# One product's PSUM bank in a four-layer graph network: the bank of the turned rows or the bank of the variances

### Which function is being tuned?

```python
def gcn_conv(x, W, b, src, dst, norm, num_nodes):
    h = x @ W
    msg = h[src] * norm[:, None]
    out = jax.ops.segment_sum(msg, dst, num_segments=num_nodes)
    return out + b
```

### Which lines change?

In the groups of stages C, E and F that have no tick, and in group 24 of each of these stages, the product is written to bank 4 and `mix` reads it there. The turning of the next group's rows into bank 6 then waits for the scan of the group before (`total`) where it waited for its `mix` (`mixed`). The product into bank 4 waits for the units' logarithms of the variances (`std`), which read bank 4, and for the `mix` before.

```diff
+        def apart(i):
+
+            st, g = order[i]
+            return st in "CEF" and (g == n - 1 or not ticks[i])
+
+        def mixing(i):
+
+            return bank[4] if apart(i) else bank[6]
+
...
                 def turn_rows(i, g):
                     pe.wait_ge(s["gs"], i + 1)
-                    if i > n:
+                    if i > n and apart(i - 1):
+                        pe.wait_ge(s["total"], i)
+                    elif i > n:
                         pe.wait_ge(s["mixed"], i - n)
...
                     pe.wait_ge(s["scaled"], i - 2 * n + 1)
-                    pe.matmul(bank[6][:, 0:w], weights[st], scaled[:, 0, 0:w], start=True, stop=True) \
+                    if apart(i):
+                        need(pe, nd.s["std"][2], min(ticks[i].start - 2, UNITS))
+                        need(pe, nd.s["std"][3], min(ticks[i].start - 4, UNITS))
+                        pe.wait_ge(s["mixed"], i - n)
+                    pe.matmul(mixing(i)[:, 0:w], weights[st], scaled[:, 0, 0:w], start=True, stop=True) \
                         .then_inc(s["product"], 1)
...
-                        act.activation(mixed[:, 0, 0:w], bank[6][:, 0:w], ACT.Relu if st in "CE" else ACT.Identity,
+                        act.activation(mixed[:, 0, 0:w], mixing(i)[:, 0:w], ACT.Relu if st in "CE" else ACT.Identity,
                                        bias=C["bias"][:, layer:layer + 1]).then_inc(s["mixed"], 1)
```

### What does the profiler show before the change?

One profiled execution on the slowest core, in us unless ns is written; L12 is line 12 of the kernel. 1 busy time (PEld: TensorE's weight loads), 2 busy tenths in 40 slices (PEclk: granted clock), 3 DMA queues, 4 the chain that ended last, 5 costly groups with the idle time before them and its releaser, 6 DMA issues.

```text
span 2443.7 us, 26381 instructions
## 1 busy us (share of the span) xinstructions
PE 1785.7 (73%) x6414; PEld 872.1 (36%) x6414; DVE 1845.2 (76%) x3016; ACT 1377.4 (56%) x3086; POOL 1781.6 (73%) x1776
## 2 busy tenths in 40 slices
PE   3888888874998588878999878868999788860000
PEld 1333333322444244334444334434444344430000
DVE  6999998746888488986999688886999799960000
ACT  2766676632887365546888655546888666620000
POOL 6777777776777777736777577756777577777776
PEclk9999999986999799978999888988999899975555
DMA  3344443224776354434444356654444455440000
GB/s 71 90 124 129 127 123 97 71 75 132 233 240 216 115 182 128 133 115 107 129 131 130 102 167 188 184 170 115 128 130 129 112 139 136 129 133 22 23 21 20
DMA packets 223229, 302.24 MB, mean 124 GB/s; under 512 B 78896, under 2 KB 85165, under 8 KB 222952
## 3 DMA queue, kind: packets, MB, share of 16 engines
q1 hardware_dynamic: 166632, 249.64, 31.3%
q0 software_dynamic: 56448, 50.92, 11.6%
HBM read 156.13 MB, written 144.91 MB: 123 GB/s over the span
## 4 chain that ended last, share of the span: by engine, by line
DVE 23%; POOL 21%; issue 14%; PE 10%; ACT 6%; DMA 1%; DVEq 0%; POOLq 0%; SPq 0%; ACTq 0%
POOL mn_ring L529 13%; POOL out_dram L1889 8%; DVE node_h L1407 5%; PE bank L1197 5%; DVE mn_total L1581 4%; DVE node_x L1431 2%; DVE node_h L1452 1%; DVE mn_ring L1566 1%; ACT node_square L1326 1%; DVE node_mean L1414 1%; DVE mn_scaled L1597 1%; ACT node_std L1310 1%; PE bank L1206 1%; PE bank L1201 1%; PE bank L1191 1%
## 5 line engine op out<-in xcount | busy, mean ns | idle before, releaser
L529 POOL DMA_INDIRECT mn_ring<-slot_rows,addr_i x980 | 976.8, 997 | 390.4 <-issue 295.5
L1197 PE MATMUL bank<-node_x,center 128*128 128x512 f32 x492 | 250.8, 624 | 97.0 <-DVE node_h L1407 92.7
L1326 ACT ACTIVATE node_square<-bank 128x512 f32<-128x512 f32 x246 | 145.9, 593 | 222.6 <-PE bank L1197 222.6
L1201 PE MATMUL bank<-node_square,mean 128*128 128x512 f32 x492 | 265.5, 622 | 3.4 <-ACT node_std L1305 2.7
L1206 PE MATMUL bank<-node_h,wconv 128*128 128x512 f32 x492 | 266.1, 624 | 0.3 <-DVE mn_sums L1719 0.3
L529 POOL DMA_INDIRECT found<-node_table,look_i x196 | 209.7, 1070 | 74.9 <-issue 62.8
L529 POOL DMA_INDIRECT xin<-in_x_dram,src_i x192 | 195.2, 1017 | 64.3 <-issue 57.6
L529 POOL DMA_INDIRECT xin<-in_x_dram,dst_i x192 | 196.5, 1023 | 58.5 <-issue 58.5
L1889 POOL DMA_INDIRECT out_dram<-keep,scat_i x196 | 193.1, 985 | 62.5 <-issue 62.5
L1211 PE MATMUL bank<-node_act,wconv 128*128 128x512 f32 x442 | 230.9, 605 | 1.9 <-ACT node_act L1320 1.9
L1320 ACT ACTIVATE node_act<-bank,bias 128x512 f32<-128x512 f32 x246 | 170.5, 693 | 86.0 <-PE bank L1206 86.0
(11 more groups left out here) (337 smaller groups left out, 3807.0 us busy)
## 6 DMA issues: line engine op xcount, KB each, us to landing
out_dram<-node_rows SPq DMA_DIRECT2D x98, 256.0 KB, 3.4
mn_rin<-res SPq DMA_DIRECT2D x96, 256.0 KB, 3.6
slot_rows<-node_rows SPq DMA_DIRECT2D x96, 256.0 KB, 2.1
slot_rows<-keep SPq DMA_DIRECT2D x96, 256.0 KB, 2.3
mn_fcol<-f_rows SPq DMA_DIRECT2D x192, 128.0 KB
res<-mn_x SPq DMA_DIRECT2D x72, 256.0 KB, 3.0
node_x_in<-in_x_dram SPq DMA_DIRECT2D x64, 256.0 KB, 3.0
mn_ring<-slot_rows,addr_i POOLq DMA_INDIRECT x980
```

The lines of the kernel that those rows point to most:

```text
L529: return eng.indirect_dma_start(out=dest, out_offset=None, in_=table, in_offset=bass.IndirectOffsetOnAxis(ap=index, axis=0))
L1197: pe.matmul(bank[i][:, :], C["center"][:, :], src, start=True, stop=True).then_inc(s["centered"][i], 1)
L1201: pe.matmul(bank[4][:, :], C["mean"][:, :], nd.square[:, i - 1, :], start=True, stop=True) \
L1326: act.activation(nd.square[:, i - 1, :], bank[i][:, :], ACT.Square).then_inc(s["squared"][i], 1)
```

### What were the times without the change?

| what | us |
|---|---|
| time, median of 3 (2444.05 to 2446.86) | 2444.54 |
| the profiled execution's span | 2443.7 |
| PE (TensorE) busy | 1785.7 |
| DVE (VectorE) busy | 1845.2 |
| ACT (ScalarE) busy | 1377.4 |
| POOL (GpSimd) busy | 1781.6 |
| POOL, gathers into `mn_ring`, 980 of them, mean 997 ns | 976.8 |
| POOL, scattered writes to the output, 196 of them | 193.1 |
| stage C: its last store lands | at 1372.06 |
| stage E: its last store lands | at 1922.62 |
| first scattered write to the output | at 2180.34 |

### What did the forecast say?

At the ends of C and E the chain turn, scan, scale, product, mix, next turn was taken to bound the kernel. Four handovers of 0.85 us give 2444.54 - 3.4 = 2441.1 us, range 2439.2 to 2443.8.

### Did it help?

Run time stayed within half a per cent, down by 0.29%.

| | kernel before | changed kernel |
|---|---|---|
| median of 7 runs, us | 2444.54 | 2439.68 |
| lowest and highest, us | 2443.61, 2446.97 | 2435.55, 2441.89 |
| ratio, 95% interval | | 0.9971 (0.9961 to 0.9981) |
| span of the profiled execution, us | 2443.7 | 2438.9 |

By the ratio the change saves 0.29%, or 7.1 us (4.6 to 9.5: the interval times 2444.5); by the two medians 4.9 us. Measured a second time, with 12 runs against 25, the medians were 2440.99 and 2446.77 us, the ratio 0.9980 (0.9970 to 0.9989), which is 4.9 us (2.7 to 7.3). The kernel is faster, by about 0.2 to 0.3%.

A forecast was written before the change was run, and what follows sets the result against it.

The forecast's parts named there:

- 4 x 0.85 = 3.4 us: Ends of stages C and E: two handovers in each, 0.85 us apiece, forecast to save 3.4 us together.
- a few tenths: Extra gain, in us, if the turn of group 23 also moves into TensorE's full clock; outside the 3.4 us sum.
- The handover: Ends of C and E: the next turn follows the product at once instead of waiting for mix, 0.85 us each.
- Each stage's last store lands some 1.7 us sooner: Ends of C and E: last store some 1.7 us sooner, so the next stage's first gather starts as much sooner.
- Nothing is added on the path: Ends of C and E: new waits on the units' logarithms were met in earlier ticks, and the mix before has ended.
- The gain reaches the end whole: Stage D and the output writes run on GpSimd without gaps, F's start follows its gathers: all 3.4 us kept.
- The feared way to a slower end: Shifted stage D: 30 more of 196 gathers take 1.27 us, not 0.95, adding 9.6 us; 2450.7 us; slower: chance 0.04.
- In F the change brings nothing: Stage F: quiet groups run while GpSimd is busy with last gathers and writes; its 4.0 us of waits concern earlier groups.
- Within 0.2%: Whole kernel: changed time within 0.2% of the time before, chance 0.82; faster by over 0.2% had 0.14.

### Why was the prediction right in its mechanism and too small in its size?

**The main cause, shown.** At the ends of stages C and E the turning of the next group's rows no longer waits until ScalarE's mix has read the product from their bank; a higher clock of TensorE came with it and by the traces brought about a third of the gain. With the other bank but the old wait the kernel took 1.0005 of the time before (0.9996 to 1.0014) and the gap of 0.87 us stood there again, so it is the earlier turn and not the bank. At equal clock the change shortens the time from the scan of group 22 to the issue of the stage's last store from 13.66 to 11.90 us at the full clock (stage E, both kernels with small extra products in TensorE's gaps, here called fillers, that keep its clock up), and from 17.04 to 14.92 us where the clock had fallen ahead of group 22's product (stage C, one execution without the change there and one with it). That is 1.8 and 2.1 us a stage, 3.5 to 4.2 us for the two. The Trainium skill, "PSUM — Partial Sum Buffer", section "Summary: rules for kernel authors", says to write a different bank, or at least a different quadrant, where one is read while a matmul runs. The trace of the changed kernel agrees: mix reads bank 4 from 1359.64 us on while the turn, begun at 1359.39, writes bank 6, and neither waits for the other. In this handover all runs kept to that, so none shows what happens otherwise.

**The step that failed: "4 x 0.85 = 3.4 us" as the whole sum.** The prediction counted two handovers from product to turn in each of two stages, took the idle time ahead of a turn for the value of each, and left "a few tenths" for the clock. The traces put the whole at 6.0 us; two terms were off.

- *The handover* is worth more than the idle time ahead of the turn. Counted from product start to turn start it went from 2.00 to 0.96 us at the full clock and from 2.95 to 1.87 us at the fallen one, 1.04 and 1.08 us, not 0.85. Mix started 0.04 us behind the product's end as the trace gives it, but the turn 0.16 to 0.21 us ahead of it (that end is modelled, so only the starts are measured). At the full clock 0.3 us a stage is lost again, as ScalarE is still taking group 23's rows when the last product ends (mix started 1.05 us after that product's start, without the change 0.74).
- *The clock* was the large miss. Counted from the scan of group 22 to the next stage's first gather, the 8 ends of C and E that were traced without the earlier turn there and without fillers took 18.41 us in the mean (18.03 to 18.98); in all of them the clock was low from group 23's turn on, or sooner. With the change it stayed full to the last product in 3 of 6 (14.09, 14.78 and 14.80 us) and fell on the way or before in the other 3 (15.82, 16.21 and 16.88); the mean is 15.43 us. So an end costs 2.98 us less, two of them 6.0 us, where equal clocks give 3.5 to 4.2. About 2 us of the gain (1.8 to 2.5) come from the clock, by so few ends. The clock of whole executions bears it out: 0.8825 in the mean of 12 runs with the change, 0.8798 in 25 without. That the clock follows what TensorE does is shown by the fillers: put into the kernel before, they gained 3.9 us (0.9984, 0.9974 to 0.9994), and its two ends went to 16.17 us, with product and turn in one bank as before. The Trainium skill, "TensorE: Matmul & The Clock Gate", section "What's actually happening", says that the clock is set by how busy the engine has been recently; the fillers' traces agree, with a mean granted clock of 1.00 over the products and turns of three of their four ends and 0.83 in the fourth. That the shorter gaps are what keeps it up in the changed kernel without fillers is only argued, and in three of six ends they did not suffice.

6.0 us lies inside both intervals of the whole change (4.6 to 9.5, and 2.7 to 7.3). The 3.4 us lie inside the second only.

**"Each stage's last store lands some 1.7 us sooner."** Too even. Relative to the scan of group 22, the gather that waits for it came between 1.2 and 3.9 us sooner than in the trace before, by the clock of the execution.

**"Nothing is added on the path"** by the product's new waits on the units' logarithms: right. The wait ahead of group 22's product was 2.75 us before and 2.81 and 2.75 after, ended by VectorE's scaling in each.

**"The gain reaches the end whole" through stage D: compatible with the times, not shown piece by piece.** Two ends that cost 6.0 us less stand beside 7.1 and 4.9 us less for the whole, each with some 2.4 us of uncertainty. From its first scan to that of E, stage D took 277.15 and 280.27 us with the change, and 279.22, 279.12 and 281.05 in kernels without it in C or E. It neither gives back nor adds anything that stands out of its own wander of some 2 us. The feared way to a slower end, 30 more slow gathers in D, did not show: 30 and 29 of its 196 gathers took over 1.2 us with the change, 28 before.

**"In F the change brings nothing":** right within the noise. With F alone changed the kernel took 1.0004 of the time before (0.9995 to 1.0014); GpSimd was on its way from the last gathers to the writes without a gap.

**The time.** 2441.1 us was forecast, 2439.68 measured, inside the range of 2439.2 to 2443.8; 2444.54 less the 7.1 us of the ratio, 2437.5, would lie outside, so that the time fell inside says little for the sum. As a difference 3.4 us were forecast, and the ratio says 7.1 in the first measurement and 4.9 in the second. "Within 0.2%" was held likeliest by far; both measurements sit at that line or beyond it, and the chance of more was set too low because the clock was left out.

What stays open: with C alone and E alone changed, the kernels took 1.7 and 1.5 us less, with 2.2 us of uncertainty each. The traces' 3.0 us per stage are compatible with it, but the times alone would not have shown them. Open is also why the clock stays full at one end and falls at another that began alike.

### What carries over to other kernels?

Where two results share a bank, look for the reader that the next writer waits for, and ask whether a bank is free just in that stretch; what is won is counted from start to start of the instructions, not by the idle time in front of the second. On a chain that hangs on TensorE with gaps, price its clock as well: a change that closes gaps may bring more than the waits it takes away, and may bring it in one execution and not in the next. Compare a change of this size by a stretch that starts right before it, since an execution's absolute times wander by more.

### What did the runs show of the hardware that was not expected?

- The same kernel keeps the full clock at the end of one stage and loses it at that of another, and the other way round in its next trace: 16.88 and 14.78 us in one execution, 14.09 and 16.21 in the other. The times alone do not show this as a wider spread: 7 runs of the changed kernel spread over 6.3 us and 7 of the kernel before over 3.4, but later 12 of the changed one over 7.1 and 25 of the kernel before over 13.3.
- Idle work pays: small products that nobody reads, in gaps of 0.9 to 2.8 us, made the kernel before faster by 0.16% and together with the change by 0.31% (0.9969, 0.9954 to 0.9984).
- A turn began 0.96 us after the product ahead of it had begun (1.87 at the fallen clock), but mix, which reads that product, only 1.16 us after (2.12). By the modelled end of the product the turn began 0.16 us (0.21) ahead of it and mix 0.04 us behind.
